# A gated linear attention layer with a feed-forward branch on 8 cores: per-buffer DMA counters, the epilogue split in two, and the first layer norm put ahead of the weight split

## The chip, the cores and the metric

The kernel runs on all 8 cores of one Trainium2 chip. Each core takes one of the eight sequences of the batch and all the weights; the cores exchange nothing. The metric is the device time of the slowest core, in microseconds (us).

## What is computed

The reference, cut to what matters (x is 8 x 2048 x 1024; four heads, key width 256 and value width 512 per head):

```python
xn = layernorm(x)
# gated linear attention, per head
q = (xn @ Wq) * dk ** -0.5;  k = xn @ Wk;  v = xn @ Wv;  g = xn @ Wg
gk = log_sigmoid(xn @ Wgk1 @ Wgk2 + bgk2) / 16
S = S * exp(gk_t)[:, None] + k_t[:, None] * v_t[None, :]      # for every token t
o_t = q_t @ S
o = o * rsqrt(mean(o * o) + 1e-5) * g_norm_weight * (g * sigmoid(g))
attn = o @ Wo
ffn = relu(xn @ w1 + b1) @ w2 + b2                             # width 4096
out = x + attn + ffn
```

## The kernel before, in words

**Split.** Before any layer work, every weight matrix is turned from float32 into a pair of bfloat16 matrices, a high part and a low part (what the high part misses), so that each product becomes three bfloat16 matmuls. `emit_split` does it in 256 pieces of 128 x 512: SyncE loads a piece (256 KB) into one of eight landing buffers (`h_v`, `h_g`, L348), ScalarE copies it to bfloat16 (L352), VectorE forms the difference (L356), ScalarE's queue stores the high part (L361) and GpSimd's queue the low part (L364), 128 KB each. The staging buffers are the same SBUF memory that later holds the weights of v, g, w1 and w2. `emit_wgk1_split` does the same for one small matrix (L370 to L374), which stays in SBUF.

**Tiles.** The 2048 tokens are taken in four tiles of 512, each in four chunks (j = 0 to 3) of 128. Per tile, `emit_A0` loads x chunk by chunk (L430), takes its mean and variance on VectorE and ScalarE (L433 to L451), normalizes (L454), and transposes it on TensorE in 8 blocks per chunk (L460), which ScalarE and VectorE bring back as high and low part (L463, L467). Then comes `u` (L489), a narrow product for the gates. Then four heads, then the feed-forward part in 8 groups (L868 first product, L910 to L917 second product), then x is added and the tile stored (L955).

**A head.** q and k (L526, 96 matmuls) and v and g (L587 to L602) are computed for the whole tile; z (L552) with ScalarE's Exp and Ln gives the gates. Then the chunk loop runs the recurrence. In chunk j: `emit_gates(j + 1)` (L682 scan, L687 to L714), `emit_otm_evac(j - 1)` brings the output of the chunk before out of PSUM into `o_tm[(j - 1) % 2]` (L625, L629), k is transposed (L731), P = k q is formed (L743) and masked by VectorE (L751, `k_p`), then the outputs (L759 with P, L764 with the state), then the two state updates (L779 on TensorE, L785 on VectorE). `o_tm` is written out of PSUM banks 5 and 6, which L759 overwrites in the next chunk.

**The epilogue.** `emit_epilogue(jp)` takes one chunk's output through its norm and gate. Its elementwise part: ScalarE squares and sums (L637), Ln and Exp for the inverse root (L640, L643), Exp of -g and plus one (L646, L649); VectorE takes the reciprocal (L652), multiplies by g (L654) and by the output and the root (L657, in place in `o_tm`). Its transposing part: four TensorE transposes into PSUM bank 2 (L665), ScalarE's high part (L669, `h_ogh`), VectorE's low part (L673, `h_ogl`). It is called in chunk j for j - 2, and after the loop for the last two chunks. The small results `ssum`, `srms`, `sils` and `gg` have one buffer each. Then the output projection (L809 to L816, 96 matmuls a head) reads `ogh` and `ogl` and writes banks 2 and 3.

**Order and waits.** There is no scheduler: each engine executes its instructions in the order in which `OP` is called. `Prog._deps` works out semaphore waits from the names of what an instruction reads and writes. Each compute engine has one counter. Each DMA names a `stream`, and each stream has a counter that grows by 16 per DMA. The two lines that matter:

```python
            if is_dma:
                val = self.cnt[sid]
```

So a wait on a DMA asks for all DMAs that the stream has been given up to then. The high and the low part of a weight buffer share a stream (`wv0` for both `wvh_cs[0]` and `wvl_cs[0]`), so the load of the low part first waits until the high part has landed. The loads of v, g, w1 and w2 are issued on GpSimd's queue (L394, L397, L406, L408), those of q, k, wo, x and the stores of the output on SyncE's.

## Time and profile before

| what | value |
|---|---|
| time, median of 3 runs | 5318.85 us (5312.85 to 5796.58) |
| the profiled execution: its own time | 5326.23 us |
| span in the profile, slowest core (core 3) | 5324.7 us |
| spans of all cores | 5290.7 to 5324.7 us |
| mean granted TensorE clock | 0.867 on each core |
| busy: TensorE matmul, weight load | 66%, 38% of the span |
| busy: VectorE, ScalarE, GpSimd | 27%, 13%, 7% |

The profile is of one execution, on its slowest core. All later times are positions in that span, in us from its start. PE is TensorE, PEld its weight loads, DVE VectorE, ACT ScalarE, POOL GpSimd, SP SyncE; a "q" behind a name means its queue of DMA issues. In a timeline row the first number is the start, the second the time, "xN" the count of instructions merged in the row, and the bracket the idle time of the engine ahead of it and what ended it.

### The profile page before, as it was taken

Reading aid. Unit: us, or ns where it says so; the run is one execution under the profiler, and the core shown is the slowest. Engines: PE = TensorE matmul, PEld = TensorE weight load, DVE = VectorE, ACT = ScalarE, POOL = GpSimd, SP = SyncE. Lnnn points to the kernel's source line nnn. Section 1 sums busy time; section 2 is a strip of 40 time slices with the busy share of each in tenths; the row PEclk is TensorE's granted clock in tenths of the full one; section 3 lists DMA queues with packets and bytes.
Section 4 is the critical chain, followed back from the end, with each engine's and each line's share of the span. In section 5 each row is a group of like instructions: output and inputs, shape, how many; then the busy total and the mean of one; then the engine's idle time right before and its main releaser. Section 6 shows DMA issues by size and latency. Waiting matters only on the chain.

```text
span 5324.7 us, 50963 instructions; the slowest of 8 cores (5290.7 to 5324.7 us)
## 1 busy us (share of the span) xinstructions
PE 3521.9 (66%) x17640; PEld 2040.4 (38%) x17640; DVE 1427.7 (27%) x2280; ACT 717.3 (13%) x1858; POOL 349.7 (7%) x662
## 2 busy tenths in 40 slices
PE   0000775776995765776996765775996766865997
PEld 0000543553442543543442534543442434543443
DVE  3333223223222223223222223223222223123222
ACT  3333111101001111111000111101000111111000
POOL 3222000000000000000000000000000000000000
PEclk9999987887997887887998877887998777887999
DMA  9999210111223110111223101111223110100222
GB/s 258 266 278 260 76 44 28 56 64 36 87 91 103 48 36 29 63 56 39 88 87 111 48 32 32 64 48 35 85 91 119 52 32 32 64 24 28 79 95 76
DMA packets 176735, 431.33 MB, mean 81 GB/s; under 512 B 22737, under 2 KB 55633, under 8 KB 176482
## 3 DMA queue, kind: packets, MB, share of 16 engines
q0 software_dynamic: 67584, 234.92, 13.4%
q1 hardware_dynamic: 72034, 159.57, 10.2%
q10 hardware_dynamic: 36864, 33.57, 2.6%
q8 instruction: 146, 2.39, 0.2%
q14 instruction: 107, 0.88, 0.1%
HBM read 352.48 MB, written 75.50 MB: 80 GB/s over the span
## 4 chain that ended last, share of the span: by engine, by line
PE 65%; DVE 13%; DMA 9%; ACT 7%; issue 5%; ACTq 0%; DVEq 0%; SPq 0%; POOL 0%; POOLq 0%
PE pb L868 13%; PE pb L526 6%; PE pb L910 4%; PE pb L917 4%; PE pb L914 4%; DVE k_sils L652 4%; DMA h_g<-w_l 4%; PE pb L764 4%; PE pb L809 3%; PE pb L759 2%; PE pb L779 2%; PE pb L813 2%; PE pb L816 2%; PE pb L587 2%; PE pb L590 2%
## 5 line engine op out<-in xcount | busy, mean ns | idle before, releaser
L460 PE MATMUL pb<-c_ident,k_xntm 128*128 128x128 f32 x128 | 50.4, 445 | 690.5 <-DVE k_xntm L454 651.6
L910 PE MATMUL pb<-w_wgh,f_h1h 128*128 128x512 bf16 x1024 | 403.8, 394 | 88.3 <-DVE f_h1l L887 88.3
L868 PE MATMUL pb<-t_xnfh,w_wvh 128*128 128x512 bf16 x1024 | 388.0, 379 | 29.8 <-DVE t_attn L934 29.8
L917 PE MATMUL pb<-w_wgh,f_h1l 128*128 128x512 bf16 x1024 | 403.4, 394 | 0.0
L914 PE MATMUL pb<-w_wgl,f_h1h 128*128 128x512 bf16 x1024 | 403.3, 394 | 0.0
L868 PE MATMUL pb<-t_xnfh,w_wvl 128*128 128x512 bf16 x1024 | 388.1, 379 | 0.0
L868 PE MATMUL pb<-t_xnfl,w_wvh 128*128 128x512 bf16 x1024 | 388.0, 379 | 0.0
L665 PE MATMUL pb<-c_ident,k_otm 128*128 128x128 f32 x256 | 69.5, 427 | 477.9 <-DVE k_otm L657 477.9
L934 DVE SCALAR_TENSOR_TENSOR t_attn<-pb,t_attn 128x512 f32<-128x512 f32 x224 | 147.0, 688 | 645.3 <-PE pb L917 633.6
L587 PE MATMUL pb<-w_wvh,t_xnfh 128*128 128x256 bf16 x1024 | 286.7, 280 | 28.6 <-ACT h_spf L562 28.6
L460 PEld LDWEIGHTS pb<-c_ident,k_xntm 128*128 128x128 f32 x128 | 23.0, 184 | 718.9 <-issue 718.2
L809 PE MATMUL pb<-w_woh,h_ogh 128*128 128x512 bf16 x512 | 212.1, 414 | 119.3 <-DVE t_attn L837 68.5
L590 PE MATMUL pb<-w_wgh,t_xnfh 128*128 128x256 bf16 x1024 | 286.4, 280 | 0.0
L593 PE MATMUL pb<-w_wvl,t_xnfh 128*128 128x256 bf16 x1024 | 285.9, 279 | 0.0
L596 PE MATMUL pb<-w_wgl,t_xnfh 128*128 128x256 bf16 x1024 | 285.7, 279 | 0.0
L599 PE MATMUL pb<-w_wvh,t_xnfl 128*128 128x256 bf16 x1024 | 285.4, 279 | 0.0
L602 PE MATMUL pb<-w_wgh,t_xnfl 128*128 128x256 bf16 x1024 | 285.3, 279 | 0.0
L882 ACT ACTIVATE f_h1h<-k_gg 128x512 bf16<-128x512 f32 x128 | 80.5, 629 | 1448.3 <-DVE k_gg L877 1448.3
L610 DVE COPY h_v<-pb 128x256 f32<-128x256 f32 x128 | 54.4, 425 | 711.3 <-PE pb L602 711.3
L785 DVE SCALAR_TENSOR_TENSOR st_S<-st_S,k_alast,pb 128x512 f32<-128x512 f32 x128 | 95.6, 747 | 534.7 <-PE pb L779 534.7
L665 PEld LDWEIGHTS pb<-c_ident,k_otm 128*128 128x128 f32 x256 | 45.8, 217 | 501.7 <-issue 501.7
L652 DVE RECIPROCAL k_sils<-k_sils 128x512 f32<-128x512 f32 x64 | 214.3, 3349 | 69.0 <-ACT k_sils L649 69.0
(146 smaller groups left out, 5663.1 us busy)
## 6 DMA issues: line engine op xcount, KB each, us to landing
w_wvh<-w_hi POOLq DMA_DIRECT2D x64, 512.0 KB, 3.7
w_wvl<-w_lo POOLq DMA_DIRECT2D x64, 512.0 KB, 3.5
w_wgh<-w_hi POOLq DMA_DIRECT2D x64, 512.0 KB, 4.3
w_wgl<-w_lo POOLq DMA_DIRECT2D x64, 512.0 KB, 3.6
h_v<-w_l SPq DMA_DIRECT2D x64, 256.0 KB, 13.3
h_g<-w_l SPq DMA_DIRECT2D x64, 256.0 KB, 13.4
t_x<-x SPq DMA_DIRECT2D x32, 512.0 KB, 4.9
w_wvh<-wv_hi POOLq DMA_DIRECT2D x32, 512.0 KB, 3.9
```

The source lines that it names most:

```text
L526: last = t.matmul(pb[bk][:, 0:PW], wgt[:, k * 128:(k + 1) * 128], mov[k][:, sl], start=first, stop=(k == 7 and wgt is wl))
L587: last = t.matmul(pb[bv][:, 0:256], xh, wvh_cs[half][:, ksl], start=(k == 0), stop=False)
L590: last = t.matmul(pb[bg][:, 0:256], xh, wgh_cs[half][:, ksl], start=(k == 0), stop=False)
L593: last = t.matmul(pb[bv][:, 0:256], xh, wvl_cs[half][:, ksl], start=False, stop=False)
L596: last = t.matmul(pb[bg][:, 0:256], xh, wgl_cs[half][:, ksl], start=False, stop=False)
L599: last = t.matmul(pb[bv][:, 0:256], xl, wvh_cs[half][:, ksl], start=False, stop=(k == 7))
L652: OP("vector", lambda v: v.reciprocal(sil_s[:], sil_s[:]), reads=["sils"], writes=["sils"])
L809: last = t.matmul(pb[bk][:, 0:512], oh, woh_cs[dpart][:, dsl], start=first[dpart], stop=False)
L868: last = t.matmul(pb[bank][:, 0:tile_tok], w_ap, mov[k][:, 0:tile_tok], start=first, stop=(k == 7 and lo_pass))
L910: last = t.matmul(pb[bk][:, 0:512], hh, wgh_cs[jpi][:, wsl], start=first[bk], stop=False)
L914: last = t.matmul(pb[bk][:, 0:512], hh, wgl_cs[jpi][:, wsl], start=False, stop=False)
L917: last = t.matmul(pb[bk][:, 0:512], hl, wgh_cs[jpi][:, wsl], start=False, stop=(slot == 3))
```

## The change

Four things, none of which changes what is computed:

1. `_deps` waits for the exact count of the DMA that matters, no longer for the whole stream; the high and the low part of each weight buffer, and the four stores of a tile's output, get streams of their own.
2. `emit_epilogue` keeps its elementwise part and is called in chunk j for j - 1.
3. Its transposing part becomes `emit_og`, called in chunk j for j - 2. Behind the loop stand `emit_epilogue(3)`, `emit_og(2)`, `emit_og(3)`.
4. `emit_A0(0)`, the layer norm of the first tile, is emitted ahead of the weight split; for the other tiles it stays where it was.

```diff
--- before.py
+++ after.py
@@ -62,8 +62,6 @@
             if tag is None:
                 return
             sid, val, is_dma = tag
-            if is_dma:
-                val = self.cnt[sid]
             if deps.get(sid, 0) < val:
                 deps[sid] = val
 
@@ -382,9 +380,9 @@
             "wk": (wkh_cs, wkl_cs, wk_hi, wk_lo, "wk")}[mat]
         s = 2 * h + c2
         OP("sync", lambda ss, s=s: ss.dma_start(out=bh[c2][:], in_=hi[s]),
-           reads=SCRK(key), writes=[f"{key}hcs{c2}"], dma=True, stream=f"{key}{c2}")
+           reads=SCRK(key), writes=[f"{key}hcs{c2}"], dma=True, stream=f"{key}h{c2}")
         OP("sync", lambda ss, s=s: ss.dma_start(out=bl[c2][:], in_=lo[s]),
-           reads=SCRK(key), writes=[f"{key}lcs{c2}"], dma=True, stream=f"{key}{c2}")
+           reads=SCRK(key), writes=[f"{key}lcs{c2}"], dma=True, stream=f"{key}l{c2}")
 
     def load_vg(mat, h, half, ext=()):
         bh, bl, hi, lo, key = {
@@ -393,10 +391,10 @@
         s = 2 * h + half
         OP("gpsimd", lambda g, s=s: g.dma_start(out=bh[half][:], in_=hi[s]),
            reads=SCRK(key), writes=[f"{key}hcs{half}"] + list(ext), dma=True,
-           stream=f"{key}{half}")
+           stream=f"{key}h{half}")
         OP("gpsimd", lambda g, s=s: g.dma_start(out=bl[half][:], in_=lo[s]),
            reads=SCRK(key), writes=[f"{key}lcs{half}"] + list(ext), dma=True,
-           stream=f"{key}{half}")
+           stream=f"{key}l{half}")
 
     def load_w12(mat, jp):
         bh, bl, hi, lo, key, strm = {
@@ -404,23 +402,20 @@
             "w2": (wgh_cs, wgl_cs, w2_hi, w2_lo, "wg", "wg")}[mat]
         b = jp % 2
         OP("gpsimd", lambda g, jp=jp, b=b: g.dma_start(out=bh[b][:], in_=hi[jp]),
-           reads=SCRK(mat), writes=[f"{key}hcs{b}"], dma=True, stream=f"{strm}{b}")
+           reads=SCRK(mat), writes=[f"{key}hcs{b}"], dma=True, stream=f"{strm}h{b}")
         OP("gpsimd", lambda g, jp=jp, b=b: g.dma_start(out=bl[b][:], in_=lo[jp]),
-           reads=SCRK(mat), writes=[f"{key}lcs{b}"], dma=True, stream=f"{strm}{b}")
+           reads=SCRK(mat), writes=[f"{key}lcs{b}"], dma=True, stream=f"{strm}l{b}")
 
     def load_wo(h):
         for dpart in range(2):
             OP("sync", lambda s, h=h, dpart=dpart: s.dma_start(
                out=woh_cs[dpart][:], in_=wo_hi[2 * h + dpart]),
                reads=SCRK("wo"), writes=[f"wohcs{dpart}"], dma=True,
-               stream=f"wo{dpart}")
+               stream=f"woh{dpart}")
             OP("sync", lambda s, h=h, dpart=dpart: s.dma_start(
                out=wol_cs[dpart][:], in_=wo_lo[2 * h + dpart]),
                reads=SCRK("wo"), writes=[f"wolcs{dpart}"], dma=True,
-               stream=f"wo{dpart}")
-
-    emit_wgk1_split()
-    emit_split(10 ** 6)
+               stream=f"wol{dpart}")
 
     def emit_A0(a0tile):
         a0t0 = a0tile * tile_tok
@@ -470,9 +465,14 @@
                    op0=ALU.mult, op1=ALU.subtract),
                    reads=[PB[bank], f"xnfh{k}_{j}"], writes=[f"xnf{k}_{j}"])
 
+    emit_A0(0)
+    emit_wgk1_split()
+    emit_split(10 ** 6)
+
     for tile in range(n_tiles):
         t0 = tile * tile_tok
-        emit_A0(tile)
+        if tile > 0:
+            emit_A0(tile)
 
         xnf_tile = [f"xnf{k}_{j}" for k in range(8) for j in range(JC)]
 
@@ -659,6 +659,10 @@
                    op0=ALU.mult, op1=ALU.mult),
                    reads=[otk, "srms", "gg"], writes=[otk])
 
+            def emit_og(jp):
+                ot = o_tm[jp % 2]
+                otk = f"otm{jp % 2}"
+
                 def og_tr(t, ot=ot):
                     last = None
                     for dc in range(4):
@@ -789,12 +793,15 @@
                        reads=[f"S{h}{c2}", f"alast{c2}_{x}", PB[7]],
                        writes=[f"S{h}{c2}"])
 
+                if j > 0:
+                    emit_epilogue(j - 1)
                 if j > 1:
-                    emit_epilogue(j - 2)
+                    emit_og(j - 2)
 
             emit_otm_evac(JC - 1)
-            emit_epilogue(JC - 2)
             emit_epilogue(JC - 1)
+            emit_og(JC - 2)
+            emit_og(JC - 1)
 
             for j in range(JC):
                 def wo_mms(t, j=j):
@@ -958,7 +965,7 @@
                        reads=[f"attn{j}", f"x{ob}"], writes=[f"attn{j}"])
                     OP("sync", lambda s, j=j, r0=r0: s.dma_start(
                        out=out_hbm[r0:r0 + C, :], in_=attn_c[j][:]),
-                       reads=[f"attn{j}"], dma=True, stream="out")
+                       reads=[f"attn{j}"], dma=True, stream=f"out{j}")
     p.wait_all_streams("sync")
     p.build()
     return nc, p
```

TensorE's order of instructions stays the same throughout. Line numbers behind L144 move: L652, L654 and L657 stay, L665 becomes L669, L673 becomes L677, L682 becomes L686, L751 becomes L755 and L785 becomes L789.

VectorE in a head, from the state updates of chunk 1 (L785, L789: `st_S`) to the mask of P in chunk 2 (L751, L755: `k_p`). L682 and L686 are the scan of the gates. Before:

```order
L785 SCALAR_TENSOR_TENSOR st_S_1<-st_S_1,k_alast,pb 128x512
L682 SCALAR_TENSOR_TENSOR k_at<-c_ones,h_spf 128x128
L702 TENSOR_TENSOR k_qt<-k_qt,h_qf 128x128
L708 TENSOR_TENSOR k_kt<-k_kt,h_kf 128x128
L682 SCALAR_TENSOR_TENSOR k_at<-c_ones,h_spf 128x128
L702 TENSOR_TENSOR k_qt<-k_qt,h_qf 128x128
L708 TENSOR_TENSOR k_kt<-k_kt,h_kf 128x128
L751 TENSOR_TENSOR k_p<-pb,c_triu 128x128
```

Now:

```order
L789 SCALAR_TENSOR_TENSOR st_S_1<-st_S_1,k_alast,pb 128x512
L652 RECIPROCAL k_sils<-k_sils 128x512
L654 TENSOR_TENSOR k_gg<-h_g,k_sils 128x512
L657 SCALAR_TENSOR_TENSOR k_otm<-k_otm,k_srms,k_gg 128x512
L686 SCALAR_TENSOR_TENSOR k_at<-c_ones,h_spf 128x128
L706 TENSOR_TENSOR k_qt<-k_qt,h_qf 128x128
L712 TENSOR_TENSOR k_kt<-k_kt,h_kf 128x128
L686 SCALAR_TENSOR_TENSOR k_at<-c_ones,h_spf 128x128
L706 TENSOR_TENSOR k_qt<-k_qt,h_qf 128x128
L712 TENSOR_TENSOR k_kt<-k_kt,h_kf 128x128
L755 TENSOR_TENSOR k_p<-pb,c_triu 128x128
```

The reciprocal, the product with g and the product with the output (L652 to L657) of chunk 0 have come in ahead of the gates of chunk 3 and of the mask of chunk 2.

VectorE behind the last state update of a head (chunk 3), up to the output projection. Before:

```order
L652 RECIPROCAL k_sils<-k_sils 128x512
L654 TENSOR_TENSOR k_gg<-h_g,k_sils 128x512
L657 SCALAR_TENSOR_TENSOR k_otm<-k_otm,k_srms,k_gg 128x512
L673 SCALAR_TENSOR_TENSOR h_ogl<-pb,h_ogh 128x512
L652 RECIPROCAL k_sils<-k_sils 128x512
L654 TENSOR_TENSOR k_gg<-h_g,k_sils 128x512
L657 SCALAR_TENSOR_TENSOR k_otm<-k_otm,k_srms,k_gg 128x512
L673 SCALAR_TENSOR_TENSOR h_ogl<-pb,h_ogh 128x512
L652 RECIPROCAL k_sils<-k_sils 128x512
L654 TENSOR_TENSOR k_gg<-h_g,k_sils 128x512
L657 SCALAR_TENSOR_TENSOR k_otm<-k_otm,k_srms,k_gg 128x512
L673 SCALAR_TENSOR_TENSOR h_ogl<-pb,h_ogh 128x512
```

Now:

```order
L652 RECIPROCAL k_sils<-k_sils 128x512
L654 TENSOR_TENSOR k_gg<-h_g,k_sils 128x512
L657 SCALAR_TENSOR_TENSOR k_otm<-k_otm,k_srms,k_gg 128x512
L677 SCALAR_TENSOR_TENSOR h_ogl<-pb,h_ogh 128x512
L652 RECIPROCAL k_sils<-k_sils 128x512
L654 TENSOR_TENSOR k_gg<-h_g,k_sils 128x512
L657 SCALAR_TENSOR_TENSOR k_otm<-k_otm,k_srms,k_gg 128x512
L677 SCALAR_TENSOR_TENSOR h_ogl<-pb,h_ogh 128x512 x2
```

One of three elementwise parts has left this place, and the low parts (`h_ogl`) of chunks 2 and 3 stand together at the end, behind the last elementwise part.

SyncE's queue at the program's start, with its waits. `D_splgk` is the landing of the small gate matrix, `Sscalar` and `Svector` the counters of ScalarE and VectorE. Before:

```order
L277 DMA r_b2row<-b_l 1x1024
L279 DMA r_gnwf<-gnw_l 128x4
L370 DMA h_v<-wgk_l 128x128
L348 DMA h_v<-wq_l 128x512 [waits D_splgk,Sscalar,Svector]
L348 DMA h_v<-wq_l 128x512 x3
```

Now:

```order
L277 DMA r_gnwf<-gnw_l 128x4
L425 DMA t_x<-x 128x1024 x2
L425 DMA t_x<-x 128x1024 [waits D_x0,Svector,Sscalar]
L425 DMA t_x<-x 128x1024 [waits D_x1,Svector,Sscalar]
L368 DMA h_v<-wgk_l 128x128
L346 DMA h_v<-wq_l 128x512 [waits D_splgk,Sscalar,Svector]
```

The four loads of x stand ahead of the split, and the first load of a piece still waits until ScalarE and VectorE have split the small matrix, which in their order now comes behind the whole layer norm.

## Rows read from the trace of the kernel before

**Rows 1.** Page, the chain that ended last, shares of the span by engine.

```profile
PE 65%; DVE 13%; DMA 9%; ACT 7%; issue 5%; ACTq 0%; DVEq 0%; SPq 0%; POOL 0%; POOLq 0%
```

**Rows 2.** The waits, all engines: line, waited for, us in total, times, longest.

```profile
PE pb L665 <- DVE k_otm L657: 477.9, 64, 9.5
...
POOL w_wgl L408 <- DMA w_wgh<-w_hi: 269.1, 63, 6.1
```

**Rows 3.** Timeline, third head of tile 0, between chunk 2's state update and chunk 3's outputs.

```profile
1037.94 3.35 DVE L652 RECIPROCAL k_sils<-k_sils 128x512 f32<-128x512 f32 x1
...
1042.19 0.75 DVE L657 SCALAR_TENSOR_TENSOR k_otm<-k_otm,k_srms,k_gg 128x512 f32<-128x512 f32 x1
1043.09 1.09 PE L665 MATMUL pb<-c_ident,k_otm 128*128 128x128 f32 x4 [5.91 <-DVE k_otm L657]
...
1044.98 0.69 DVE L673 SCALAR_TENSOR_TENSOR h_ogl<-pb,h_ogh 128x512 bf16<-128x512 f32 x1 [2.04 <-ACT h_ogh L669]
...
1045.59 0.28 DVE L751 TENSOR_TENSOR k_p<-pb,c_triu 128x128 f32<-128x128 f32 x1
...
1046.15 2.04 PE L759 MATMUL pb<-h_v,k_p 128*128 128x256 f32 x4 [0.70 <-ACT k_khtm L736]
```

**Rows 4.** Timeline, same head, from chunk 3's last state update to the output projection.

```profile
1055.16 3.34 DVE L652 RECIPROCAL k_sils<-k_sils 128x512 f32<-128x512 f32 x1
...
1060.30 1.09 PE L665 MATMUL pb<-c_ident,k_otm 128*128 128x128 f32 x4 [5.91 <-DVE k_otm L657]
...
1070.73 1.09 PE L665 MATMUL pb<-c_ident,k_otm 128*128 128x128 f32 x4 [9.35 <-DVE k_otm L657]
...
1073.27 0.20 ACT L640 ACTIVATE k_srms<-k_ssum 128x1 f32<-128x1 f32 x1
...
1075.11 3.35 DVE L652 RECIPROCAL k_sils<-k_sils 128x512 f32<-128x512 f32 x1 [1.79 <-ACT k_sils L649]
...
1079.36 0.75 DVE L657 SCALAR_TENSOR_TENSOR k_otm<-k_otm,k_srms,k_gg 128x512 f32<-128x512 f32 x1
1080.47 1.09 PE L665 MATMUL pb<-c_ident,k_otm 128*128 128x128 f32 x4 [8.65 <-DVE k_otm L657]
...
1083.31 0.58 PE L809 MATMUL pb<-w_woh,h_ogh 128*128 128x512 bf16 x1 [1.75 <-DVE h_ogl L673]
```

**Rows 5.** Timeline, same head, TensorE where chunk 2's outputs start.

```profile
1028.80 2.04 PE L759 MATMUL pb<-h_v,k_p 128*128 128x256 f32 x4 [3.26 <-ACT k_otm L629]
```

**Rows 6.** Timeline, start of the program, VectorE and SyncE's queue.

```profile
10.79 0.69 DVE L294 COPY r_b2bc<-pb 128x512 f32<-128x512 f32 x1 [2.36 <-PE pb L289]
...
11.75 1.75 SPq L348 DMA_DIRECT2D h_v<-wq_l  x4
```

**Rows 7.** Timeline, end of the split: SyncE's queue, VectorE, GpSimd's queue.

```profile
488.05 18.06 SPq L430 DMA_DIRECT2D t_x<-x  x3
...
502.13 1.22 DVE L433 TENSOR_REDUCE k_sx<-t_x 128x1 f32<-128x1024 f32 x1
...
508.02 0.55 POOL L394 DMA_DIRECT2D w_wvh<-wv_hi  x1 [4.86 <-issue]
```

**Rows 8.** The chain that ended last, first tile, u to z: start, us, what.

```profile
542.51 6.90 PE pb L489 x24
549.42 20.83 PE pb L526 x96
...
573.09 2.05 PE pb L552 x4
```

**Rows 9.** Windows, the split: PE, PEld, DVE, ACT, POOL busy; PEclk; DMA share; GB/s.

```profile
14.00:488.00 474.00, 0.00 (x0) 0.00 (x0) 173.57 (x248) 159.01 (x248) 133.44 (x247) 1.00 1.04 275
```

**Rows 10.** Page, one group of DMA issues: count, KB each, us to landing.

```profile
w_wvh<-w_hi POOLq DMA_DIRECT2D x64, 512.0 KB, 3.7
```

**Rows 11.** Windows, the head of rows 3 to 5, columns as in rows 9.

```profile
1030.00:1034.00 4.00, 4.00 (x11) 3.17 (x11) 0.00 (x0) 1.27 (x3) 0.00 (x0) 0.52 0.00 0
1051.00:1055.00 4.00, 2.28 (x10) 1.37 (x8) 1.25 (x2) 0.00 (x0) 0.00 (x0) 1.00 0.00 0
```

## The prediction

> **What bounds the kernel now.** I read the chain of waits first. TensorE makes up 65% of the chain that ended last, VectorE 13%, DMA 9% (the split) and ScalarE 7% [rows 1]. So the kernel is a TensorE kernel with holes, and the question is which holes the change touches. The waits by engine name them. TensorE's largest wait inside the tiles is for the last elementwise step of the epilogue (L657), ahead of the transposes at L665: 477.9 us in 64 waits, 4 for each of the 16 heads (4 tiles x 4) [rows 2]. None of the 21 groups of TensorE's waits names a DMA: no weight load is late for it.
>
> The timeline of one head shows where the 64 waits stand. One is in the chunk loop, after chunk 2's state update: the reciprocal starts at 1037.94, TensorE idles 5.91 us and transposes at 1043.09 [rows 3]. Three stand behind the loop, of 5.91, 9.35 and 8.65 us [rows 4]. Together 29.8 us, and 16 x 29.8 = 477: the heads are alike, so one head can be worked out and taken 16 times.
>
> **The epilogue, gap by gap.** The order of instructions on TensorE is unchanged, so only waits move. The elementwise part costs VectorE 5.0 us: from 1037.94 to 1042.19 + 0.75 = 1042.94 [rows 3]. ScalarE's share of it runs under the output matmuls in the loop and stays there.
>
> Gap 0 to 1: no elementwise part before or after the change. No cost.
>
> Gap 1 to 2: the part of chunk 0 now stands here, ahead of the gates of chunk 3 and of the mask of chunk 2, which chunk 2's outputs wait for. VectorE is the chain in this gap, and nothing of TensorE's runs there that could hide it: +5.0 us. TensorE idles 3.26 us here already [rows 5], so this becomes some 8.3. Bounds: at best 1.7 (5.0 less those 3.26), at worst 5.0 and a hand-over of 0.7 [rows 3], 5.7.
>
> Gap 2 to 3: the part of chunk 1 takes the place of chunk 0's. What goes is the trip through TensorE and ScalarE: now the transposes wait for L657 and the low part (L673) for them. After the change the transposes of chunk 0 have long had their input and run right behind the state update, so the low part follows L657 at once. Before: from the reciprocal to the outputs 1046.15 - 1037.94 = 8.2 us. After: 5.0, the low part's 0.6 (1044.98 to 1045.59), and 0.56 from the mask to the outputs [rows 3], 6.2 us. That is -2.0 us, between 0 and -2.7.
>
> Behind the loop: now 1083.31 - 1055.16 = 28.15 us from the first reciprocal to the projection, three elementwise parts in a row, each with its transposes [rows 4]. After, two parts are left. With T the first reciprocal: chunk 2's part ends at T + 5.0. ScalarE may overwrite `srms` for chunk 3 only then, at about T + 5.15; from there it is 1.84 us to the next reciprocal (1073.27 to 1075.11), T + 7.0; that part takes 5.0 (1075.11 to 1080.11), T + 12.0. The transposes of chunk 2 are done under it, and ScalarE's high part too, but its low part stands behind it on VectorE: 0.65, T + 12.65. Only then is bank 2 free for the transposes of chunk 3, some 0.2 later; and from transposes to projection it is 1083.31 - 1080.47 = 2.84 [rows 4]: T + 15.7. That is -12.4 us. The least it can be is one whole step, 1070.73 - 1060.30 = 10.4 [rows 4].
>
> Per head +5.0 - 2.0 - 12.4 = -9.4 us; 16 heads: -150 us. From the bounds, the weak end is 10.4 + 0 - 5.7 = 4.7 per head, the strong end 12.4 + 2.7 - 1.7 = 13.4; the value taken is that of the rows for each gap, since every engine's order is known.
>
> **The layer norm ahead of the split.** At the program's start VectorE is free at 10.79 + 0.69 = 11.5 [rows 6]. The norm took 542.51 - 502.13 = 40.4 us [rows 7, 8] and will again, as a chain between four engines: it ends near 51.9. The order of SyncE's queue tells that the first piece of the split waits for the split of the small gate matrix, which is now behind the norm; so the first piece is not loaded at 11.75 [rows 6] but at some 52.6: the split moves by 40.9 us. It ran at 275 GB/s with all DMA engines busy [rows 9], and no piece of it can be loaded under the norm. The norm is thus not hidden, only moved; what its move brings must come at the split's end.
>
> There, now: SyncE's queue reaches the x loads at 488.05, the first has landed at 502.13, norm, u (6.9), q and k from 549.42, and v and g from 573.09 + 2.05 = 575.1 [rows 7, 8]. After: the queue reaches the q and k weights at 488.05 + 40.9 = 529.0. They no longer wait for all stores of the split, only for their own matrices' (24 semaphores each, long reached). The first pair is as large as one x chunk (2 x 256 KB), so I let it take the same 14.1 us: 543.0. u has been done at 52. q, k and z take 575.1 - 549.4 = 25.7, so v and g start at 568.8: -6.4 us. At best q's weights are there 10 us sooner, -16. At worst v and g wait: GpSimd may load them only when all stores of the staging buffers have landed, 508.02 + 40.9 = 549 [rows 7]; before them and half of v and g stand 2 MB of q and k, 2 MB of wo and 2 MB of their own, 6 MB at 275 GB/s or 22.9 us: 571.8, and if SyncE's loads also slow the last stores by as much again, 590: +15.
>
> The trace has these transfers on one pool of engines (DMA share 1.04 with three queues issuing) [rows 9]. The Trainium skill says the same ("DMA: Bandwidth & Descriptors", Issuing engines are not separate DMA queues): starting DMAs from several engines saves only issue time. That speaks against the early q, k and wo loads; by it the late end is the likelier one, the case "start not repaid" below.
>
> **The counters.** GpSimd's wait for the high part before it issues the low part goes (269.1 us in 63 waits for one of four such groups [rows 2]). A 512 KB load lands in 3.7 us [rows 10], and TensorE waits for none, so nothing on the chain gets shorter: 0. Two loads at once take longer each, but end sooner as a pair. More counters mean more waits at the first matmul of a block; q and k's 96 matmuls in four blocks, each with such a wait, take 20.83 us [rows 8], 217 ns each, without a gap: 0. The output's own streams are waited for a head later: 0.
>
> **The sum.** -150 - 6 = -157 (rounded), so the profiled execution's 5326.2 becomes 5169. It lies 7 us above the median of the runs, 5318.85, so the forecast is 5162 us.
>
> **The rivals.** *The clock takes a part back.* In chunk 2 the granted clock is 0.52, the lower level (1.2 GHz) for most of the stretch, and 1.00 (2.4 GHz) at the state updates of chunk 3 [rows 11]. A longer idle in gap 1 to 2 could leave the state updates at the lower level: 2.28 us of TensorE in 1051 to 1055 would double, in two chunks, +4.6 per head, 73 in all: 5235. For it: the idle grows from 3.3 to 8.3 us. Against it: after 5.9 us of idle ahead of chunk 3 (with a few transposes in it) the updates ran at 1.00 all the same, since the outputs before them keep TensorE busy. The Trainium skill ("TensorE: Matmul & The Clock Gate", HAM oscillation) warns of just this: a gap in front of short work makes every block start at the half clock. The trace agrees for the start of each chunk, but it starts low already before the change.
>
> *Start not repaid.* The late end above, +15 in place of -6: 5183.
>
> *More is gained.* The strong end: gap 1 to 2 costs 1.7 only, 16 x 3.3 = 53 less: 5109. For it: TensorE's own idle there. Against it: VectorE is what TensorE waits for.
>
> *Slower.* ScalarE's share of the elementwise part now stands ahead of the next gates on ScalarE. If it no longer ended under the outputs, each part in the loop would cost a whole step of 10.4 us [rows 4] in place of 5.0: gap 1 to 2 +10.4, gap 2 to 3 10.4 + 1.2 - 8.2 = +3.4, behind the loop -12.4, so +1.4 per head: 22 - 6 = +16, 5335. It decides from the point where the share ends after the state update. Against it: now both run side by side in chunks 2 and 3, with the reciprocal starting the moment the update is through (no idle in its rows) [rows 3, 4].
>
> **How the numbers follow.** Forecast 0.64; clock 0.12 (5235); start not repaid 0.11 (5183); more gained 0.09 (5109); slower 0.04 (5335). The forecast's own spread is 5125 to 5190. The range must leave out no more than 2 in 10: from 5105, the strong end, to 5245, the clock case. About 2% is what a measurement of this kernel tells from no change, 106 us: below 5212 lie the forecast, the start and the gain, 0.84; 0.14 is within 2%, and 0.02 is left for slower by more.
>
> **What would show it.** In the changed profile TensorE's wait for L657 ahead of the transposes falls from 477.9 to some 180 us (two waits a head are gone, about 4 and 7 us are left), while its wait ahead of the outputs (L763) grows by 5 us in chunk 2 and by as much in chunk 3. From the last state update's reciprocal to the projection it is 15.7 us. A head takes 9.4 us less. The first split load starts near 52.6, v and g near 569. GpSimd issues high and low part together, with no time won. The forecast is wrong if heads shrink by less than 5 us, if the state updates run at the lower clock, or if v and g start after 575.

## The result, and the profile after

The changed kernel takes 5169.66 us, median of 10 runs. Against the kernel before, run beside it, the ratio is 0.9716 [0.9689, 0.9743]: 151 us faster than 5318.85, between 137 and 165. The forecast was 157. Many runs of both kernels were lengthened because half of the chip ran at a lower clock; the ratios leave them out, and so does the "undisturbed span" below, the median over groups of four cores that show none of it.

| | before | after |
|---|---|---|
| the profiled execution: its own time | 5326.23 us | 5161.72 us |
| its spans, all cores | 5290.7 to 5324.7 us | 5135.2 to 5160.1 us |
| mean of the eight spans | 5307.7 us | 5147.9 us |
| mean granted TensorE clock | 0.867 | 0.841 |

The slowest core is now core 0; it was core 3. So I compare sums of one core with the same core. Of the page of the kernel after, the span, the busy times, the granted clock in 40 slices and the chain that ended last:

```profile
span 5160.1 us, 51115 instructions; the slowest of 8 cores (5135.2 to 5160.1 us)
...
PE 3469.3 (67%) x17452; PEld 2015.5 (39%) x17640; DVE 1420.3 (28%) x2280; ACT 718.8 (14%) x1858; POOL 348.2 (7%) x662
...
PEclk7555888888998888898998888888998788888999
...
PE 65%; DVE 13%; DMA 10%; ACT 6%; issue 5%; ACTq 0%; DVEq 0%; SPq 0%; POOLq 0%
```

The shares of the chain barely differ from [rows 1]: the kernel is still TensorE with holes. The holes have moved, and the waits say where. TensorE's waits inside the tiles (line, waited for, us in total, times, longest):

```profile
PE pb L669 <- DVE h_ogl L677: 188.5, 31, 6.4
PE pb L763 <- ACT k_otm L629: 184.2, 32, 8.5
...
PE pb L763 <- DVE k_p L755: 69.7, 27, 5.1
...
PE pb L763 <- ACT k_sils L646: 25.8, 5, 5.2
PE pb L669 <- ACT k_sils L646: 6.5, 1, 6.5
```

The wait ahead of the transposes was 477.9 us in 64 times [rows 2]. It is 188.5 + 6.5 = 195.0 in 32, two a head. What stood in chunk 2's and chunk 3's epilogue has partly come back ahead of the outputs (L763): 184.2 + 69.7 + 25.8 = 280 us in 64 waits, against 131 before (three groups at L759). These are the two sides of the trade: 283 us of waits gone in one place, 149 more in the other.

The same head as in [rows 3 to 5], on core 0, VectorE and TensorE. First the gap ahead of chunk 2's outputs, then the one ahead of chunk 3's, then the tail:

```profile
1001.37 3.35 DVE L652 RECIPROCAL k_sils<-k_sils 128x512 f32<-128x512 f32 x1
...
1005.62 0.75 DVE L657 SCALAR_TENSOR_TENSOR k_otm<-k_otm,k_srms,k_gg 128x512 f32<-128x512 f32 x1
...
1010.71 2.04 PE L763 MATMUL pb<-h_v,k_p 128*128 128x256 f32 x4 [8.32 <-ACT k_otm L629]
...
1018.14 0.60 PE L669 MATMUL pb<-c_ident,k_otm 128*128 128x128 f32 x4
...
1019.07 3.35 DVE L652 RECIPROCAL k_sils<-k_sils 128x512 f32<-128x512 f32 x1
...
1023.99 0.68 DVE L677 SCALAR_TENSOR_TENSOR h_ogl<-pb,h_ogh 128x512 bf16<-128x512 f32 x1
...
1025.12 2.04 PE L763 MATMUL pb<-h_v,k_p 128*128 128x256 f32 x4 [4.99 <-DVE k_p L755]
...
1034.79 3.35 DVE L652 RECIPROCAL k_sils<-k_sils 128x512 f32<-128x512 f32 x1
...
1039.88 0.20 ACT L640 ACTIVATE k_srms<-k_ssum 128x1 f32<-128x1 f32 x1 [3.17 <-DVE k_otm L657]
1040.75 1.08 PE L669 MATMUL pb<-c_ident,k_otm 128*128 128x128 f32 x4 [6.29 <-DVE h_ogl L677]
...
1041.72 3.35 DVE L652 RECIPROCAL k_sils<-k_sils 128x512 f32<-128x512 f32 x1 [1.33 <-ACT k_sils L649]
...
1047.68 1.09 PE L669 MATMUL pb<-c_ident,k_otm 128*128 128x128 f32 x4 [5.85 <-DVE h_ogl L677]
...
1049.58 0.69 DVE L677 SCALAR_TENSOR_TENSOR h_ogl<-pb,h_ogh 128x512 bf16<-128x512 f32 x1 [2.25 <-ACT h_ogh L673]
1050.89 0.63 PE L820 MATMUL pb<-w_wol,h_ogh 128*128 128x512 bf16 x1 [2.12 <-DVE h_ogl L677]
```

Ahead of chunk 2's outputs TensorE now idles 8.32 us where it idled 3.26 [rows 5]: VectorE does its elementwise part first (1001.37 to 1005.62 + 0.75), the gates after it. In the loop the transposes start at 1018.14 without any idle; they did after 5.91 us [rows 3]. In the tail two reciprocals stand where three stood. From the first of them to the projection it is 1050.5 - 1034.79 = 15.7 us (the projection's first record is missing; its second matmul has the row at 1050.89, some 0.4 behind), against 28.15 [rows 4].

One head can mislead, so here are the means over all 16 heads of a core, from the starts of the output matmuls, of the last state update and of the projection in the timelines (the standard deviation over the heads is at most 0.35 us, in the last part but one 0.8; single heads differ by up to 1.8):

| us, mean over 16 heads, core 3 | before | after | difference | forecast |
|---|---|---|---|---|
| outputs 0 to outputs 1 | 13.03 | 13.22 | +0.2 | 0 |
| outputs 1 to outputs 2 | 13.28 | 18.35 | +5.07 | +5.0 |
| outputs 2 to outputs 3 | 17.44 | 14.50 | -2.94 | -2.0 |
| outputs 3 to last state update | 8.39 | 8.33 | -0.1 | 0 |
| last state update to projection | 28.87 | 16.42 | -12.45 | -12.4 |
| sum | 81.01 | 70.82 | -10.2 | -9.4 |

Core 0 has the sum 81.31 and 71.47, -9.8. So the heads gave 16 x 10.2 = 163 us on core 3 and 157 on core 0. Core 3's span became 178.6 us shorter, core 0's 151.7. Summed over the program, the other pieces differ by:

| us, sum over the program | core 3 | core 0 | mean of 8 cores |
|---|---|---|---|
| the 16 heads, outputs 0 to projection | -163.0 | -157.5 | -159.1 |
| start of the program's first v and g matmul | -7.6 | +0.1 | -1.4 |
| a projection's start to the next piece, 16 times | -12.9 | +1.1 | -5.9 |
| v and g to outputs 0, 16 times | +4.1 | +4.2 | +5.5 |
| the three boundaries between tiles | +6.7 | +9.5 | +8.3 |
| all else | -5.9 | -9.1 | -7.3 |
| span | -178.6 | -151.7 | -159.8 |

The forecast had put everything but the first two rows at nothing. The boundaries lose on each of the eight cores, by 4.6 to 13.6 us.

### The profile page after: what moved, and what is told of

It is laid out like the page before. It is cut to its first block, busy times and chain, and to the rows that moved or that the text cites. A ratio compares the mean times of both kernels' runs of the same rounds, so it can differ in the third digit from the quotient of the medians.

```text
span 5160.1 us, 51115 instructions; the slowest of 8 cores (5135.2 to 5160.1 us)
## 1 busy us (share of the span) xinstructions
PE 3469.3 (67%) x17452; PEld 2015.5 (39%) x17640; DVE 1420.3 (28%) x2280; ACT 718.8 (14%) x1858; POOL 348.2 (7%) x662
## 3 DMA queue, kind: packets, MB, share of 16 engines
q1 hardware_dynamic: 72034, 159.57, 10.2%
## 4 chain that ended last, share of the span: by engine, by line
PE 65%; DVE 13%; DMA 10%; ACT 6%; issue 5%; ACTq 0%; DVEq 0%; SPq 0%; POOLq 0%
PE pb L875 13%; PE pb L526 6%; PE pb L917 5%; PE pb L924 5%; PE pb L921 5%; DVE k_sils L652 4%; PE pb L768 4%; PE pb L783 3%; PE pb L816 3%; PE pb L763 3%; PE pb L820 2%; PE pb L823 2%; PE pb L587 2%; PE pb L590 2%; PE pb L596 2%
## 5 line engine op out<-in xcount | busy, mean ns | idle before, releaser
L526 PE MATMUL pb<-t_xnfl,w_wqh 128*128 128x512 bf16 x244 | 93.2, 382 | 482.3 <-DMA w_wql<-wq_lo 481.2
L763 PE MATMUL pb<-h_v,k_p 128*128 128x256 f32 x256 | 129.4, 660 | 279.6 <-ACT k_otm L629 184.2
L789 DVE SCALAR_TENSOR_TENSOR st_S<-st_S,k_alast,pb 128x512 f32<-128x512 f32 x128 | 95.6, 747 | 530.2 <-PE pb L783 530.2
L820 PE MATMUL pb<-w_wol,h_ogh 128*128 128x512 bf16 x512 | 211.9, 414 | 34.2 <-DVE h_ogl L677 34.2
L526 PEld LDWEIGHTS pb<-t_xnfh,w_wqh 128*128 128x128 bf16 x256 | 25.2, 98 | 512.8 <-issue 483.4
L652 DVE RECIPROCAL k_sils<-k_sils 128x512 f32<-128x512 f32 x64 | 214.2, 3347 | 21.7 <-ACT k_sils L649 21.7
```

What stands on the lines that cost most here:

```text
L526: last = t.matmul(pb[bk][:, 0:PW], wgt[:, k * 128:(k + 1) * 128], mov[k][:, sl], start=first, stop=(k == 7 and wgt is wl))
L652: OP("vector", lambda v: v.reciprocal(sil_s[:], sil_s[:]), reads=["sils"], writes=["sils"])
L820: last = t.matmul(pb[bk][:, 0:512], oh, wol_cs[dpart][:, dsl], start=False, stop=False)
```

## The experiments

Each expectation stands as it was put on record before its kernel ran. The twelve runs went to three chips; figures are compared only within a chip, where the kernel before ran beside them. Its undisturbed span was 5303.0 us on the first (four kernels), 5296.7 on the second (four) and 5296.8 on the third (four). "Boundary" is from VectorE's first addition of x at a tile's end to the first reduction of the next tile's layer norm, mean of three. Before: 28.19 us on core 3, 26.78 on core 0, 27.4 over the eight cores. After: 30.43, 29.94 and 30.2.

### 1. The epilogue split alone, on the kernel before

```diff
+                if j > 0:
+                    emit_epilogue(j - 1)
                 if j > 1:
-                    emit_epilogue(j - 2)
+                    emit_og(j - 2)
```

(and the tail as in the change; old counters, old place of the norm)

> The kernel before with the epilogue split alone (no new counters, layer norm of tile 0 where it was). Theory (the whole gain is made in the chunk loops and behind them): 16 heads at 9.4 to 10.2 us less, so 150 to 163 us under before, about 5160 us; the first v and g products start near 575 as before; the stretch from the last x add of a tile to the next tile's layer norm stays at 28 us. Rival (part of the gain comes from the start or from the counters): less than 140 us. Rival (the counters cost something): this kernel is faster than the changed one.

Measured on the first chip: undisturbed span 5128.6 us against 5303.0, so 174 less, above the 150 to 163 expected. Run again on the second chip, beside the unaltered changed kernel:

> The kernel before with the epilogue split alone, again, beside the whole change on one chip. Theory: undisturbed dies near 5129 us, 10 to 20 us under the whole change. Rival: within 5 us of it.

> The changed kernel again, on one chip with the next three. Theory (the epilogue split makes the gain; counters and layer norm give nothing back): undisturbed dies near 5146 us, 10 to 20 us above the epilogue split alone. Rival (the 17 us between the two were a difference of chips and split lengths): within 5 us of it.

The split alone: ratio 0.9680 [0.9660, 0.9700], undisturbed span 5125.7 us. The whole change: 0.9692 [0.9670, 0.9714], 5133.1 us. Both within each other's interval. The whole change gives 164 us there, the epilogue split alone 171: the other three edits together give nothing. Whether they take something back the spans don't tell; the 7.4 us between the two are less than the 10 to 20 expected and lie within the noise. The heads carry most of it: from the first outputs to the projection a head takes 71.07 us on core 3 in the split alone, 71.01 with everything.

### 2. The counters alone, on the kernel before

```diff
-            if is_dma:
-                val = self.cnt[sid]
```

(and the streams of their own)

> The kernel before with the new counters alone. Theory: no head gets shorter; at each of the three tile boundaries the loads of v and g for the next tile, now two at a time, run beside the x loads that VectorE waits for, and the stretch from the last x add to the next layer norm grows from 28 to 30 us or more: +6 to +9 us in all, 5322 to 5326 us. Rival (counters cost nothing, as forecast): 0, boundary 28 us.

Measured: ratio 1.0047 [1.0008, 1.0087], undisturbed span 5303.8 us against 5303.0. Nothing by the span, at most a slight loss by the ratio. The boundary tells more: 29.66 us on core 0, which had 26.78 before, and 29.9 over the eight cores, which had 27.4. With the epilogue split and the counters together, without the norm's move:

> The epilogue split with the new counters, layer norm of tile 0 where it was. Theory (the counters cost at the tile boundaries): 5 to 9 us over the epilogue split alone, all of it between the last x add of a tile and the next layer norm (28 to 30.5 us, three times). Rival (the layer norm's move is what costs): no difference here, and all of it between this kernel and the whole change.

Ratio 0.9768 [0.9696, 0.9840], a wide interval (TensorE's mean clock in its profile is 0.82, and its parts are longer there); its undisturbed span is 5134.2 us, 8.5 above the split alone, a difference within the noise. The boundary is 30.44 us on core 0, where the split alone has 26.26, and 29.6 over the eight cores, where the split alone has 27.3. So what lengthens the boundaries is in the counters: 2.3 to 2.8 us each over the eight cores, 7 to 8 us for the three.

### 3. The norm first, without and with the counters

```diff
+    emit_A0(0)
     emit_wgk1_split()
     emit_split(10 ** 6)
```

> The kernel before with the layer norm of tile 0 ahead of the split alone, old counters. Theory: the split moves by 41 us; the q and k weights wait for all stores of the split (near 549), land some 5 us later, and q, k and z take 26 more: v and g start at 580 at the earliest, 5 us later than before, so the kernel is 0 to 10 us slower, 5320 to 5326 us. Rival (the move alone pays): v and g at or ahead of 570.

> The changed kernel without the epilogue split (new counters and layer norm ahead of the split). Theory: v and g start at 569, 6 to 8 us earlier than before, and the three tile boundaries lose 6 to 9 us: within 5 us of before, 5313 to 5320 us. Rival (both parts are free gains): 10 us or more under before.

The norm alone: 0.9972 [0.9947, 0.9996], undisturbed span 5296.8 us. With the counters: 0.9979 [0.9953, 1.0005], 5300.7. I had expected v and g to start at 580 or later without the counters, since the loads of q and k then wait for every store of the split; they started at 561.1 (mean of the eight cores). That expectation missed. What each does to the start of v and g, mean over the eight cores of one profile each:

| start of v and g, us | first chip | second chip |
|---|---|---|
| old place of the norm | 560.0 (split alone), 559.3 (counters alone) | 557.3 (split alone), 560.5 (split and counters) |
| norm first, old counters | 561.1 | |
| norm first, new counters | 550.0 | 551.4 (all), 553.4 (all, x early) |

The forecast was -6.4. Read from this table it came out as -9.7 on the first chip and -6.5 on the second, and only with both edits. But the table mixes the edits with the length of the weight split, which is the same work in every kernel and whose length differs from profile to profile. On the third chip the kernels with both edits (experiments 5 to 8) started v and g at 554.3 to 559.7, close to the 557.3 to 560.5 of kernels without them on the other two. Taken apart, with the split reckoned from the first to the last of VectorE's differences (L356 before):

| us, mean over 8 cores | split starts | split lasts | its end to v and g |
|---|---|---|---|
| before | 14.7 | 477.4 | 74.9 |
| epilogue split alone, first and second chip | 14.7, 14.9 | 469.9, 467.5 | 75.4, 74.9 |
| norm first, old counters | 55.8 | 468.9 | 36.3 |
| norm first, new counters, first chip | 55.5 | 461.9 | 32.6 |
| changed kernel, beside before and on the second chip | 55.9, 55.8 | 475.2, 463.3 | 34.5, 32.3 |

The split starts 41 us later, as forecast. The way from its end to v and g became 38.6 to 39.1 us shorter with the norm's move alone, so that v and g start some 2 us late, and 40.4 to 42.8 us shorter with both edits: between 2.0 us early and 0.8 us late. The rest of the -9.7 and -6.5 is the length of the split. The undisturbed spans agree: with the norm's move on top of the counters they fall by 3.1 us (5303.8 to 5300.7) and by 1.1 us (5134.2 to 5133.1), both within the noise.

### 4. The x loads at a tile's end issued two ahead

In the changed kernel, to see what a boundary is made of:

```diff
+                ld_x(0)
+                ld_x(1)
                 for j in range(JC):
...
+                    if j + 2 < JC:
+                        ld_x(j + 2)
                     OP("sync", lambda s, j=j, r0=r0: s.dma_start(
                        out=out_hbm[r0:r0 + C, :], in_=attn_c[j][:]),
```

> The changed kernel with the x loads of a tile's end issued two ahead of the stores that they stood behind. Theory (VectorE waits there for an x load that is issued late and lands beside the v and g loads): the stretch from the last x add of chunk 0 to the next layer norm falls from 30 to some 15 us, 15 us at each of four tile ends: 50 to 60 us under the whole change. Rival (the boundary is VectorE's own work): less than 15 us.

Ratio 0.9616 [0.9602, 0.9630], undisturbed span 5093.8 us, 39 less than the changed kernel on the same chip, where 50 to 60 were expected. The boundary is 19.7 us on core 3 in place of 30.4: 10.7 x 3 = 32 of the 39. It didn't fall to 15, because only the first two of the four x loads can be early (x has two buffers); the third is still waited for. VectorE on core 3 at the end of the first tile, third x chunk and next tile's norm:

```profile
1624.52 1.23 DVE L967 TENSOR_TENSOR t_attn<-t_attn,t_x 128x1024 f32<-128x1024 f32 x1 [4.62 <-DMA t_x<-x]
...
1633.95 1.22 DVE L428 TENSOR_REDUCE k_sx<-t_x 128x1 f32<-128x1024 f32 x1 [5.41 <-DMA t_x<-x]
```

### 5. High and low part of v and g one after the other again

My theory for the boundary: GpSimd now issues the weights of v and g for the next head as pairs, and they share the DMA engines with the x load that VectorE waits for. If so, serializing only these loads must bring the boundary back.

```diff
         OP("gpsimd", lambda g, s=s: g.dma_start(out=bl[half][:], in_=lo[s]),
-           reads=SCRK(key), writes=[f"{key}lcs{half}"] + list(ext), dma=True,
+           reads=SCRK(key) + [f"{key}hcs{half}"], writes=[f"{key}lcs{half}"] + list(ext), dma=True,
```

> The whole change, but the low part of v and g again waits for the landing of the high part (by a dependence of its own; w1, w2, q, k and wo stay as changed). Theory (two v and g loads at a time collide with the x load that VectorE waits for at the tile's end): the stretch from the last x add of chunk 0 to the next layer norm falls from 28.5 to 30.4 us back to 26 to 28, three times, 4 to 9 us in all. Rival (the boundary is the same, its length comes from the position in the run): no difference there.

The boundary is back: 27.34 us on core 3, 25.97 on core 0, 26.6 over the eight cores (30.2 and 29.8 in the two profiles of the changed kernel). Of the boundary, VectorE's waits for x make up 17.4 us here, 21.0 and 20.6 in those two, 18.3 before: the whole difference is in them. The ratio is 0.9687 [0.9659, 0.9715] on the third chip, undisturbed span 5130.4 us; 2.7 us under the changed kernel's on the second chip, which two chips can't tell from nothing. The three kernels on core 3 at the same place, the queues of GpSimd and SyncE and VectorE's addition of x. Before, one weight load at a time:

```profile
1674.61 0.54 POOL L394 DMA_DIRECT2D w_wgh<-wg_hi  x1 [18.44 <-PE pb L917]
...
1677.62 1.59 SPq L944 DMA_DIRECT2D t_x<-x  x1
1679.90 0.54 POOL L397 DMA_DIRECT2D w_wgl<-wg_lo  x1 [4.75 <-DMA w_wgh<-wg_hi]
...
1684.25 1.22 DVE L955 TENSOR_TENSOR t_attn<-t_attn,t_x 128x1024 f32<-128x1024 f32 x1 [5.79 <-DMA t_x<-x]
```

After, four weight loads in 1.7 us, and then the x load:

```profile
1626.76 0.54 POOL L392 DMA_DIRECT2D w_wgh<-wg_hi  x1 [24.25 <-PE pb L924]
1627.29 0.54 POOL L395 DMA_DIRECT2D w_wgl<-wg_lo  x1
1627.86 0.54 POOL L392 DMA_DIRECT2D w_wgh<-wg_hi  x1
...
1628.45 0.54 POOL L395 DMA_DIRECT2D w_wgl<-wg_lo  x1
...
1629.76 0.44 SPq L951 DMA_DIRECT2D t_x<-x  x1
1638.62 1.23 DVE L962 TENSOR_TENSOR t_attn<-t_attn,t_x 128x1024 f32<-128x1024 f32 x1 [7.65 <-DMA t_x<-x]
```

After, serialized:

```profile
1619.44 0.54 POOL L392 DMA_DIRECT2D w_wgh<-wg_hi  x1 [20.06 <-PE pb L924]
...
1622.44 0.37 SPq L951 DMA_DIRECT2D t_x<-x  x1
1623.49 0.54 POOL L395 DMA_DIRECT2D w_wgl<-wg_lo  x1 [3.51 <-DMA w_wgh<-wg_hi]
...
1628.68 1.22 DVE L962 TENSOR_TENSOR t_attn<-t_attn,t_x 128x1024 f32<-128x1024 f32 x1 [5.04 <-DMA t_x<-x]
```

VectorE waits 5.79, 7.65 and 5.04 us for the x load; from the load's issue to the addition it is 6.6, 8.9 and 6.2 us. The landing times show the sharing too, here for all 32 loads each of the weights of g, the ones that also stand at the boundary (view of the DMA issues: count, KB each, median us to landing). After:

```profile
w_wgh<-wg_hi POOLq DMA_DIRECT2D x32, 512.0 KB, 6.2
w_wgl<-wg_lo POOLq DMA_DIRECT2D x32, 512.0 KB, 6.9
```

Before they took 4.9 and 3.5 us, and serialized again 4.6 and 3.6.

This is what the Trainium skill states ("DMA: Bandwidth & Descriptors", Issuing engines are not separate DMA queues): loads that are issued together from several engines still share one pool. The rows agree: GpSimd's four loads and SyncE's x load stand in different queues and delay each other all the same. The forecast used the rule for the program's start and not here.

### 6. The elementwise part under the output matmuls

If in gap 1 to 2 VectorE is the chain and TensorE has nothing, then the elementwise part should stand where TensorE is the chain: behind the output matmuls of the chunk.

```diff
                    writes=[PB[5], PB[6]])
 
+                if j > 0:
+                    emit_epilogue(j - 1)
+
                 for c2 in range(2):
                     def s_mms(t, c2=c2, j=j):
...
-                if j > 0:
-                    emit_epilogue(j - 1)
                 if j > 1:
                     emit_og(j - 2)
```

> The whole change with the elementwise part of chunk j - 1 called right behind the output matmuls of chunk j, ahead of the state updates. Theory (in the changed kernel VectorE's 5.0 us stand bare between state update and mask; under the output matmuls it has 6.3 us of idle time, of which ScalarE's share takes the first 2.6): from the outputs of chunk 1 to those of chunk 2 18.3 to 14.6 us, from chunk 2 to 3 14.5 to 12.4, from the last state update to the projection 16.4 to 11.5, the updates of chunk 3 1.3 later: about 9 us a head, 149 in all, undisturbed dies near 4985 us. Rival (TensorE or its clock sets the loop by now): less than 60 us.

Ratio 0.9530 [0.9489, 0.9571], undisturbed span 5042.5 us: 254 less than before on its chip, where the changed kernel was 164 less on its own, so some 90 are gained. That is well short of the 149 expected. By the 16 heads of core 3: gap 1 to 2 15.42 us (14.6 expected), gap 2 to 3 12.49 (12.4), the state updates +1.5 (+1.3), but from the last update to the projection 13.67, where 11.5 was expected. The tail of the third head of core 3 shows why:

```profile
993.99 0.75 DVE L792 SCALAR_TENSOR_TENSOR st_S<-st_S,k_alast,pb 128x512 f32<-128x512 f32 x1 [1.50 <-PE pb L786]
...
997.84 0.63 ACT L649 ACTIVATE k_sils<-k_sils 128x512 f32<-128x512 f32 x1
...
998.57 3.35 DVE L652 RECIPROCAL k_sils<-k_sils 128x512 f32<-128x512 f32 x1 [2.75 <-ACT k_sils L649]
```

Chunk 3's part can't start before ScalarE has brought its output out and gone through five more steps, and ScalarE is called on for that only behind the last update: 998.57 - 993.99 = 4.6 us until the reciprocal. Behind it the tail is one whole elementwise part and two transposings, all on the chain.

### 7. Sigmoid a chunk earlier, transposes split, projection pulled in

The sigmoid of g needs no output of the recurrence. So its ScalarE steps go a chunk ahead, its reciprocal under the output matmuls of its own chunk, and only the multiplication with the output is left behind. The transposes use bank 0 or 1, and the projection of chunks 0 and 1 stands ahead of chunk 3's transposes.

```diff
+                emit_sil_dve(j)
+                if j > 0:
+                    emit_norm_act(j - 1)
+                    emit_mul(j - 1)
+                if j > 1:
+                    emit_ogl(j - 2)
+                if j + 1 < JC:
+                    emit_sil_act(j + 1)
...
             for j in range(JC):
+                if j == 2:
+                    emit_og_tr(JC - 1)
+                    emit_ogl(JC - 1)
```

> The gate's reciprocal and product taken a chunk earlier (they don't depend on the outputs), all of the elementwise part under the output matmuls, the transposes of the outputs in PSUM banks 0 and 1, and the projections of chunks 0 and 1 ahead of the transposes of chunk 3. Theory: outputs to outputs 13.1, 13.5 and 11.5 us, from the last state update to the projection 1 to 2 us in place of 16.4: about 22 us a head, 350 in all, undisturbed dies near 4780 us. Rival (something else becomes late, as ScalarE's chain): more than 4900 us.

Ratio 0.8862 [0.8836, 0.8888], undisturbed span 4690.3 us; about 90 better than expected. By the heads of core 3: outputs 1 to 2 13.05 us, 2 to 3 10.92, and from the last update to the first matmul of the projection 0.17 where it was 16.42 (chunk 3's transposes now stand inside the projection). From outputs 0 to the projection a head takes 44.2 us, where it took 81.0 before and 70.8 after the change.

### 8. The same, with the projection in two pairs of banks and the early x loads

```diff
-                            bk = 2 + dpart
+                            bk = (2 if j % 2 == 0 else 5) + dpart
```

(and the edit of experiment 4)

> v2 with the projections of even and odd chunks in different PSUM banks (2 and 3, 5 and 6) and the x loads of a tile's end two ahead. Theory: TensorE no longer waits some 1.9 us for VectorE's add ahead of chunks 1 to 3 of the projection, 5 to 6 us a head, 80 to 90 in all, and the early x loads bring 39 us as before: 120 us under v2, near 4660 us. Rival (VectorE's adds, 16 a head, are the bound then): less than 80 us under v2.

Ratio 0.8639 [0.8614, 0.8664], median 4585.36 us, undisturbed span 4571.5 us, 119 less than experiment 7 (120 expected). It beats both kernels. The timeline of the third head of core 2, from the reciprocal of chunk 3 to the projection:

```profile
945.58 3.34 DVE L647 RECIPROCAL k_sils<-k_sils 128x512 f32<-128x512 f32 x1
945.91 1.10 PE L780 MATMUL pb<-h_v,k_p 128*128 128x256 f32 x4 [0.65 <-DVE k_p L772]
...
950.89 0.74 DVE L815 SCALAR_TENSOR_TENSOR st_S<-st_S,k_alast,pb 128x512 f32<-128x512 f32 x1
...
952.83 0.60 PE L682 MATMUL pb<-c_ident,k_otm 128*128 128x128 f32 x4
...
953.26 0.38 PE L845 MATMUL pb<-w_woh,h_ogh 128*128 128x512 bf16 x1
```

The reciprocal starts with the outputs and is covered by them and by the first state update's matmuls; the projection follows chunk 2's transposes (952.83) without idle. The price is small: the first state update on VectorE (950.89) stands behind the elementwise steps, and TensorE idles 2.3 us for it ahead of the second one's matmuls. Busy TensorE is 74% of the span now (67% after the change).

## Why the prediction was right, and where it was off

**Gap 1 to 2, +5.0.** Right: +5.07 by the means, idle 8.32 us against "some 8.3". VectorE was the chain there, and the whole part came on top. The rival "more is gained", by which TensorE's own idle would have hidden 3.3 of it, is refuted by this number.

**Gap 2 to 3, -2.0.** The mechanism was right (transposes at 1018.14 without idle, low part straight behind L657), the size off: -2.94. Of the 0.9 more, 0.78 is a thing that the forecast took for a danger, the clock. From chunk 2's outputs to its last state update it is 7.79 us where it was 8.57. The windows of 2 us around these outputs (columns as in [rows 9]), after, with the outputs at 1010.71:

```profile
1010.00:1012.00 2.00, 1.29 (x3) 1.14 (x4) 0.00 (x0) 1.73 (x8) 0.00 (x0) 0.50 0.00 0
1012.00:1014.00 2.00, 2.00 (x6) 1.55 (x6) 0.00 (x0) 1.19 (x3) 0.00 (x0) 0.50 0.00 0
1014.00:1016.00 2.00, 2.00 (x10) 1.50 (x8) 0.00 (x0) 0.00 (x0) 0.00 (x0) 0.97 0.00 0
```

and before, with the outputs at 1028.80:

```profile
1030.00:1032.00 2.00, 2.00 (x6) 1.55 (x6) 0.00 (x0) 1.27 (x3) 0.00 (x0) 0.50 0.00 0
1032.00:1034.00 2.00, 2.00 (x7) 1.61 (x6) 0.00 (x0) 0.00 (x0) 0.00 (x0) 0.55 0.00 0
```

In both the outputs start at the lower level. A window that is 0.97 on average rose near its very start, at 1014.1, 3.4 us after the outputs began; one of 0.55 rose at 1033.8, 5.0 us after them. So here a longer idle ahead of a block that started at the lower level anyway cost nothing, and chunk 2's state updates ran at 1.00. Chunk 3 of the same head shows the opposite. After, with the outputs at 1025.12:

```profile
1028.00:1030.00 2.00, 2.00 (x7) 1.55 (x6) 0.00 (x0) 0.00 (x0) 0.00 (x0) 0.50 0.00 0
1030.00:1032.00 2.00, 1.81 (x6) 1.15 (x4) 0.08 (x1) 0.00 (x0) 0.00 (x0) 0.70 0.00 0
```

The clock rises at 1031.2, 6.1 us after the outputs, and the matmuls of chunk 3's first state update (L783) take 1.44 us where chunk 2's took 1.03; before, the clock rose some 4.7 us after the outputs. Over all heads of all cores chunk 3's block takes about 7.4 us in 44 of 128 cases and about 9.0 in the others, where before it took 8.2 to 8.6 in every case. In the mean of the eight cores the blocks of chunks 0, 1 and 3 became longer by 0.19, 0.08 and 0.10 us and that of chunk 2 shorter by 0.74. The rival "the clock takes a part back" thus happened in part and was outweighed: -0.4 us a head if all of this is put down to the clock, an estimate from these means, where it had +4.6. Why the rise comes sooner or later these rows don't tell. The Trainium skill ("TensorE: Matmul & The Clock Gate", HAM oscillation) states that a wait in front of short work makes it start slow; the rows agree with that start, and the passage says nothing of how a longer wait changes it.

**Behind the loop, -12.4.** Right: -12.45, 15.7 us from reciprocal to projection in the head shown. The overwriting of `srms` paced it as worked out: ScalarE's L640 waits for L657 until 1039.88, and the next reciprocal follows at 1041.72, 1.84 us on.

**Heads in sum, -150.** Measured -163 on core 3, -157 on core 0 and -159 over the eight cores; chunk 2's shorter block, 16 x 0.78 = 12 us, is nearly all of the difference on core 3. The split alone gives 171 by the span; the 8 beyond core 3's heads lie in pieces between projection and next part (-13.6 on core 3 in that run), which vary from core to core and which I can't attribute.

**The start, -6.4.** Not borne out. The first split load starts at 51.20 (52.6 forecast), and on core 3, from which the term was worked out, v and g start at 569.3 where 568.8 was forecast. But that is luck: over the eight cores they start 1.4 us sooner, on core 0 no sooner at all, and apart from the split's own length the two edits are worth between 2.0 us early and 0.8 us late. Three sizes of the chain ahead of v and g were too short. From the first issue of q's weights to the first q matmul it was 15.9 to 18.2 us, where 14.1 was allowed; from there to z it was 22.6 to 22.9 where it was 20.7 before; and from z to v and g it was 7.5 to 8.3 where it was 6.2, since on some cores TensorE now waits for the last weights of v and g:

```profile
PE pb L587 <- DMA w_wgl<-wg_lo: 4.6, 1, 4.6
```

This is the mechanism of the rival "start not repaid", in part. (That rival's late end was also added up short: 571.8 and 22.9 more are 594.7, so +20 and not +15; the range holds either.)

**The counters, 0. This is the step that failed.** "A 512 KB load lands in 3.7 us, and TensorE waits for none, so nothing on the chain gets shorter: 0. Two loads at once take longer each, but end sooner as a pair." The first half is right and is no proof: it asks who waits for these loads, and not who waits for loads beside them. At a tile's end VectorE waits for x, loaded on another queue, at just the moment when GpSimd's pairs are issued. Measured over the eight cores: a boundary of 27.4 us became 30.2, three of them +8.3 us; 29.9 with the counters alone, 29.6 with them beside the split, and 26.6 with experiment 5. The right term was +8.

**The sum.** -150, -6 and 0 were forecast. By parts, over the eight cores of the two profiles, it was -159 for the heads, -1 for the start, +8 for the boundaries and -8 for the pieces that the forecast had put at nothing: -160. Errors of 5 to 9 us with opposite signs cancelled; the total is closer than its terms, and that part of the hit is luck.

**Slower.** It did not come: ScalarE's share ended under the outputs (the reciprocal at 1019.07 starts without idle).

## What to carry to other kernels

When in-order work is moved, ask gap by gap which engine is the chain there: a VectorE part costs its full length in a gap where TensorE waits for VectorE (+5.07 of 5.0 us) and much less where TensorE is busy (+2.1 in the gap and +1.5 at the state updates in experiment 6), so it belongs under the matmuls (experiments 7 and 8: ratios of 0.8862 and 0.8639 against 0.9692). A transfer that nobody waits for can still be on the chain's back: before loads are let loose together, look for the load on another queue that somebody does wait for. And a forecast that hits should be taken apart like one that misses, since here wrong terms cancelled.

## What the runs showed of the hardware that I had not expected

The mean granted clock of a span is not a measure of speed. It fell from 0.867 to 0.841 while the kernel became faster, and the split of the epilogue alone had 0.889 at nearly the same time. The difference is in the weight split, where TensorE does nothing. Windows of 100 to 480 us of that stretch: in the kernel after,

```profile
100.00:480.00 380.00, 0.00 (x0) 0.00 (x0) 139.62 (x199) 128.44 (x200) 107.92 (x200) 0.50 1.02 276
```

and in the kernel with the epilogue split alone (second chip), core 0,

```profile
100.00:480.00 380.00, 0.00 (x0) 0.00 (x0) 141.71 (x202) 130.06 (x202) 109.51 (x203) 1.00 1.03 282
```

TensorE is idle in both (0.00 busy) and is recorded at the upper level where it had done next to nothing so far, and at the lower where the layer norm had run first (so too with the norm's move alone: 0.50 in this stretch, and a mean of 0.823 at the span of before). That costs no time, but it makes up (1.00 - 0.50) x some 480 us / 5160 us = 0.047 of the mean, about the 0.889 less 0.841. The clock has to be read in the windows where TensorE works.

The split of the weights, the same work in every kernel here, ended up to 17 us apart on the cores of one execution (v and g start between 543 and 560 us in the changed kernel on the second chip) where a core moves 283 to 294 GB/s between 100 and 480 us. The cores with the higher rate start v and g sooner. A term of 6 us at its end can't be settled from one profile.
